# Early adjacency groups by single chunks, the split of q and k on GpSimd, and a last batch in three parts

### Which function is being tuned?

```python
Q = jnp.einsum('bnc,oc->bno', x, Wq) + bq
K = jnp.einsum('bnc,oc->bno', x, Wk) + bk
V = jnp.einsum('bnc,oc->bno', x, Wv)
score = jnp.einsum('bnc,bmc->bnm', Q, K)
score = jax.nn.softmax(score, axis=1)
score = jnp.einsum('bnm,mc->bnc', score, adj)
out = jnp.einsum('bnm,bmc->bnc', score, V)
x = _layernorm(x + out, axis=-1)
```

### What was edited?

Three adj groups instead of two are computed at the start, one 128-column chunk of each at a time, in tiles of their own that lie in the space of the probabilities. The projection of batch 0 moves into this stage, after chunk 6. ScalarE now copies the projection out of PSUM as full fp32 (qk_full), and GpSimd makes the high and the low part from that copy (VectorE for batch 0). TensorE may overwrite the projection's bank as soon as the copy is made. The last batch's columns are treated in parts of two, one and one chunks of 128 of each half, and ScalarE normalizes the first two of the three.

```diff
-EARLY_ADJ = 2
-PIECES = NCH // 2
-PIECE = EARLY_ADJ * 2 * P
+EARLY_ADJ = 3
+PIECE = EARLY_ADJ * P
+EARLY = NCH * PIECE
+PROJECT_AT = 6
...
+LAST_PARTS = (range(0, 2), range(2, 3), range(3, 4))
...
+        qk_full = sb("qk_full", [P, HALVES, BANK])
...
+        with ExitStack() as early_tiles:
+            early_raw, early_high, early_low = [
+                early_tiles.enter_context(nc.sbuf_tensor(name, [P, EARLY], dt))
+                for name, dt in (("early_raw", F32), ("early_high", F32R), ("early_low", F32R))]
+        probs = sb("probs", [P, 2, NCH, N])
...
 # TensorE, score()
                 if j == 2 and batch + 1 < B:
-                    pe.wait_ge(qk_split, (batch + 1) * HALVES + HALVES)
+                    pe.wait_ge(qk_copied, (batch + 1) * HALVES + HALVES)
...
 # TensorE, early_adj_times_x()
+                    if k == PROJECT_AT:
+                        pe.wait_ge(w_landed, 16)
+                        project(0)
...
             early_adj_times_x()
-            pe.wait_ge(w_landed, 16)
-            project(0)
-            adj_times_x(2)
-            group = 3
+            group = EARLY_ADJ
...
 # ScalarE
-            def round_qk(batch, h):
+            def copy_qk(batch, h):
                 act.wait_ge(projected, batch + 1)
-                if batch > 1:
-                    act.wait_ge(scores_ready, (batch - 1) * NCH)
-                nc.scalar.activation(qk_high[:, batch % 2, h, :], scores[0][:, h, :], ACT.Identity,
-                                     bias=bias[:, h:h + 1]).then_inc(qk_rounded, 1)
+                if batch > 0:
+                    act.wait_ge(qk_split, batch * HALVES)
+                nc.scalar.activation(qk_full[:, h, :], scores[0][:, h, :], ACT.Identity,
+                                     bias=bias[:, h:h + 1]).then_inc(qk_copied, 1)
...
 # VectorE
-            def split_qk(batch, h):
-                dve.wait_ge(qk_rounded, batch * HALVES + (h + 1))
-                nc.vector.scalar_tensor_tensor(
-                    out=qk_low[:, batch % 2, h, :], in0=scores[0][:, h, :], scalar=bias[:, h:h + 1],
-                    in1=bits(qk_high[:, batch % 2, h, :]), op0=ALU.add, op1=ALU.subtract).then_inc(qk_split, 1)
...
                 for j in SCORE_BURSTS[i]:
                     maximum(batch, j)
-                    if j == 0 and batch + 1 < B:
-                        for h in range(HALVES):
-                            split_qk(batch + 1, h)
...
 # GpSimd
+            def split_qk(batch):
+                par = batch % 2
+                for h in range(HALVES):
+                    pool.wait_ge(qk_copied, batch * HALVES + h + 1)
+                    if batch > 1 and h == 0:
+                        pool.wait_ge(scores_ready, (batch - 1) * NCH)
+                    nc.gpsimd.tensor_copy(qk_high[:, par, h, :], qk_full[:, h, :]).then_inc(qk_rounded, 1)
+                for h in range(HALVES):
+                    pool.wait_ge(qk_rounded, batch * HALVES + h + 1)
+                    nc.gpsimd.tensor_tensor(qk_low[:, par, h, :], qk_full[:, h, :], bits(qk_high[:, par, h, :]),
+                                            ALU.subtract).then_inc(qk_split, 1)
...
-            for group in range(EARLY_ADJ, NCH):
-                split_adj(group)
+            split_adj(3)
+            split_adj(4)
+            split_qk(1)
+            split_adj(5)
+            split_adj(6)
+            split_adj(7)
+            split_qk(2)
...
                 if b > 0:
                     center(b - 1)
                     normalize(b - 1)
+                if b + HEAD + 1 < B:
+                    split_qk(b + HEAD + 1)
```

More of the change, by code:

```diff
@@ L97, in gnn_resnorm_kernel @@
         rstd = sb("rstd", [P, NCH])
+        last_shift = sb("last_shift", [P, NCH])
         last_var_eps = sb("last_var_eps", [P, NCH])
@@ L103, in gnn_resnorm_kernel @@
         idle_mark = sb("idle_mark", [P, 2])
+        with ExitStack() as early_tiles:
[3 more added lines that the diff above has]
+        probs = sb("probs", [P, 2, NCH, N])
         scores = [pb(f"scores{i}", [P, HALVES, BANK]) for i in range(SCORE_BUFS)]
         acc = pb("acc", [P, 2, BANK])
-        last_into = (acc[:, LAST % 2, :], scores[1][:, 0, :])
+        last_into = (acc[:, LAST % 2, :], scores[1][:, 0, :], scores[1][:, 1, :])
+        last_mix_into = (scores[0][:, 0, :], scores[0][:, 1, :], scores[2][:, 0, :])
+        early_into = (acc[:, 0, :], acc[:, 1, :], scores[2][:, 0, :])
         w_landed = sem("w_landed")
@@ L115, in gnn_resnorm_kernel @@
         xn_landed = [sem(f"xn_landed{i}") for i in range(NCH)]
-        early_adj_landed = [sem(f"early_adj_landed{i}") for i in range(PIECES)]
+        early_adj_landed = [sem(f"early_adj_landed{i}") for i in range(NCH)]
         adj_landed = [sem(f"adj_landed{i}") for i in range(RAW_ADJ)]
@@ L131, in gnn_resnorm_kernel @@
         adj_rounded = sem("adj_rounded")
-        qk_rounded = sem("qk_rounded")
+        qk_copied = sem("qk_copied")
         exp_done = sem("exp_done")
@@ L144, in gnn_resnorm_kernel @@
         var_done = sem("var_done")
+        qk_rounded = sem("qk_rounded")
+        qk_split = sem("qk_split")
         constant_set = sem("constant_set")
@@ L163, in gnn_resnorm_kernel @@
         last_rstd_done = sem("last_rstd_done")
+        last_shifted = sem("last_shifted")
         last_centered = sem("last_centered")
-        last_normalized = sem("last_normalized")
+        last_normalized = [sem(f"last_normalized{i}") for i in range(len(LAST_PARTS))]
         BURSTS = len(AGG_BURSTS)
@@ L170, in rows, with piece, quarter, columns @@
             return slice(h * C, (h + 1) * C)
-        def piece(tile, i):
-            return tile[:, 0:EARLY_ADJ, :].rearrange("p g m -> p (g m)")[:, i * PIECE:(i + 1) * PIECE]
+        def piece(tile, k):
+            return tile[:, k * PIECE:(k + 1) * PIECE]
         def early(tile, group, k):
[L177 to L182, removed]
+            return piece(tile, k)[:, group * P:(group + 1) * P]
+        def quarter(part):
+            return slice(HALVES * part[0], HALVES * (part[-1] + 1))
+        def columns(part):
+            return slice(part[0] * P, (part[-1] + 1) * P)
         def buffer_of(j):
@@ L198, in load_xn, with load_early_adj, load_adj @@
                 sp.dma_start(x_nodes[:, k, :], xn[k]).then_inc(xn_landed[k], 16)
[L200 to L211, removed]
+            def load_early_adj(k):
+                sp.dma_start(piece(early_raw, k), adj_early[k]).then_inc(early_adj_landed[k], 16)
+            def load_adj(group):
+                n = group - EARLY_ADJ
+                if n >= RAW_ADJ:
+                    sp.wait_ge(adj_split, n - RAW_ADJ + 1)
+                sp.dma_start(adj_raw[:, n % RAW_ADJ, :], adjT[n]).then_inc(adj_landed[n % RAW_ADJ], 16)
             def double_k(batch):
@@ L226, in store @@
                 sp.dma_start(out[b], normed[:, :, :]).then_inc(out_stored, 16)
[L228 to L231, removed]
+            for k in range(NCH):
+                load_early_adj(k)
+                load_xn(k)
             sp.dma_start(weights[:, :], w_all).then_inc(w_landed, 16)
             load_x(0)
-            load_adj(2)
             load_adj(3)
+            load_adj(4)
             load_x(1)
-            load_adj(4)
+            load_adj(5)
+            load_adj(6)
             load_x(2)
             double_k(0)
-            load_adj(5)
-            load_adj(6)
+            load_adj(7)
             double_k(1)
             load_x(3)
-            load_adj(7)
             double_k(2)
@@ L253, in _ @@
             store(LAST - 1)
[L254 to L258, removed]
+            for i, part in enumerate(LAST_PARTS):
+                sp.wait_ge(last_normalized[i], 1)
+                sp.dma_start(out[LAST][:, columns(part)], y[:, quarter(part), :]).then_inc(out_stored, 16)
+            sp.wait_ge(out_stored, 16 * (LAST + len(LAST_PARTS)))
         @block.tensor
@@ L265, in project @@
                 if batch == 1:
-                    pe.wait_ge(qk_split, HALVES)
+                    pe.wait_ge(qk_copied, HALVES)
                 if batch > 1:
@@ L288, in score @@
                 if j == 2 and batch + 1 < B:
-                    pe.wait_ge(qk_split, (batch + 1) * HALVES + HALVES)
+                    pe.wait_ge(qk_copied, (batch + 1) * HALVES + HALVES)
                 elif j >= SCORE_BUFS:
                     pe.wait_ge(exp_done, batch * NCH + j + 1 - SCORE_BUFS)
+                elif j == 1 and batch == 0:
+                    pe.wait_ge(ax_copied, EARLY_ADJ)
                 elif batch > 0:
@@ L313, in product @@
                 def product(group, k, left, right, start=False, stop=False):
-                    return nc.tensor.matmul(acc[:, group, :], early(left, group, k), right[:, k, :],
+                    return nc.tensor.matmul(early_into[group], early(left, group, k), right[:, k, :],
                                             start=start, stop=stop)
@@ L325, in early_adj_times_x @@
```

(158 more changed lines are left out.)

25 lines of the change are left out of this document (11 added, 14 removed).

### What did one profiled run look like?

One profiled execution on the slowest core, in us unless ns is written; L12 is line 12 of the kernel. 1 busy time (PEld: TensorE's weight loads), 2 busy tenths in 40 slices (PEclk: granted clock), 3 DMA queues, 4 the chain that ended last, 5 costly groups with the idle time before them and its releaser, 6 DMA issues.

```text
span 180.6 us, 2804 instructions
## 1 busy us (share of the span) xinstructions
PE 173.5 (96%) x1044; PEld 102.3 (57%) x1044; DVE 126.2 (70%) x259; ACT 105.4 (58%) x176; POOL 54.2 (30%) x43
## 2 busy tenths in 40 slices
PE   7899999999999999999999999999999999999980
PEld 7587657787777764445446444543644544443750
DVE  1792527638273656869888888889888895994564
ACT  4670655456462709587586757858675665871130
POOL 1570852315050020020009006401800720458170
PEclk9999999999999999999999999999999999999998
DMA  5996477500024000600220350341024010010102
GB/s 188 349 405 249 108 221 194 177 0 0 4 60 116 0 0 4 153 23 0 61 59 0 118 114 4 104 98 30 0 91 89 0 64 0 0 58 0 62 19 99
DMA packets 7757, 14.99 MB, mean 83 GB/s; under 512 B 1088, under 2 KB 1472, under 8 KB 7744
## 3 DMA queue, kind: packets, MB, share of 16 engines
q1 hardware_dynamic: 7744, 14.82, 27.2%
HBM read 8.52 MB, written 2.10 MB: 59 GB/s over the span
## 4 chain that ended last, share of the span: by engine, by line
PE 76%; DVE 12%; DMA 4%; ACT 3%; SPq 2%; issue 1%; ACTq 0%; DVEq 0%
PE scores L301 22%; PE acc L365 22%; PE acc L347 6%; DVE neg_max L544 5%; PE acc L348 5%; PE acc L352 5%; PE acc L314 5%; PE scores L272 4%; PE acc L391 4%; DVE qk_low L534 3%; ACT probs L465 3%; DMA x_nodes<-xn 3%; DMA k_low<-qk_low 2%; PE acc L375 2%; PE scores L375 1%
## 5 line engine op out<-in xcount | busy, mean ns | idle before, releaser
L465 ACT ACTIVATE probs<-scores,neg_max 128x1024 f32<-128x1024 f32 x64 | 71.3, 1114 | 38.9 <-DVE neg_max L544 38.9
L544 DVE TENSOR_REDUCE neg_max<-scores 128x1 f32<-128x1024 f32 x64 | 75.2, 1218 | 16.9 <-PE scores L301 16.9
L365 PE MATMUL acc<-probs,ax_scaled 128*64 128x512 f32 x224 | 51.9, 598 | 0.0
L658 POOL TENSOR_TENSOR ax_scaled<-ax,recip 128x512 f32<-128x512 f32 x7 | 7.3, 1042 | 82.1 <-DVE recip L557 68.8
L301 PE MATMUL scores<-qk_high 64*128 64x512 f32 x64 | 30.0, 468 | 0.2
L301 PE MATMUL scores<-qk_high,k_high 64*128 64x512 f32 x64 | 29.9, 468 | 0.1
L365 PEld LDWEIGHTS acc<-probs,ax_scaled 128*64 128x64 f32 x224 | 14.7, 136 | 25.9 <-issue 25.5
L301 PE MATMUL scores<-qk_high,qk_low 64*128 64x512 f32 x64 | 25.0, 390 | 0.0
L301 PE MATMUL scores<-qk_high,k_low 64*128 64x512 f32 x64 | 25.0, 390 | 0.0
L301 PE MATMUL scores<-qk_low,qk_high 64*128 64x512 f32 x64 | 24.9, 389 | 0.0
L301 PE MATMUL scores<-qk_low,k_high 64*128 64x512 f32 x64 | 24.9, 389 | 0.0
(11 more groups left out here) (60 smaller groups left out, 230.8 us busy)
## 6 DMA issues: line engine op xcount, KB each, us to landing
adj_raw<-adjT SPq DMA_DIRECT2D x6, 512.0 KB, 4.6
x_nodes<-xn SPq DMA_DIRECT2D x8, 256.0 KB, 4.9
x_half<-xT SPq DMA_DIRECT2D x8, 256.0 KB, 2.9
k_high<-qk_high SPq DMA_DIRECT2D x16, 128.0 KB, 2.3
k_low<-qk_low SPq DMA_DIRECT2D x16, 128.0 KB, 2.3
out<-normed SPq DMA_DIRECT2D x7, 256.0 KB, 2.1
adj_raw<-adj_early SPq DMA_DIRECT2D x4, 256.0 KB, 4.5
out<-y SPq DMA_DIRECT2D x2, 128.0 KB, 1.7
```

The costliest lines, as they stand in the source:

```text
L365: last = nc.tensor.matmul(acc[rows(h), b % 2, :], ax_scaled[:, b % 2, j, :], probs[:, b % 2, j, h * BANK:(h + 1) * BANK], start=(j == 0), ...
L465: nc.scalar.activation(probs[:, par, j, :], buffer_of(j)[:, :, :].rearrange("p h m -> p (h m)"), ACT.Exp, bias=neg_max[:, par, j:j + 1], a ...
L544: nc.vector.tensor_reduce(neg_max[:, batch % 2, j:j + 1], buffer_of(j)[:, :, :].rearrange("p h m -> p (h m)"), AX_X, ALU.max, negate=True) ...
L658: nc.gpsimd.tensor_tensor(ax_scaled[:, b % 2, :, :], ax[:, :, b * C:(b + 1) * C], recip[:, b % 2, :].unsqueeze(2).broadcast_to([P, NCH, C] ...
```

### How long did it take before?

| what | before |
|---|---|
| time, median of 3 runs | 182.65 us (182.13 to 183.76) |
| profiled execution, its own time | 182.62 us |
| span of its trace | 180.6 us |
| granted TensorE clock, mean | 0.997 |
| PE busy | 173.5 us (96%) |
| DVE busy | 126.2 us (70%) |
| ACT busy | 105.4 us (58%) |
| POOL busy | 54.2 us (30%) |
| shares of the chain that ended last | PE 76%, DVE 12%, DMA 4%, ACT 3% |
| VectorE on the last half of the last batch | 2.50 us (175.93 to 178.43) |

### Faster or slower?

Run time went up by 18.1%.

| what | before | after |
|---|---|---|
| time, median | 182.81 us (182.13 to 183.76, 4 runs) | 216.14 us (214.94 to 216.90, 4 runs) |
| ratio to before | | 1.181, 95% interval 1.173 to 1.190 |
| span of the trace | 180.6 us | 214.9 us |
| granted TensorE clock, mean | 0.997 | 0.935 |
| PE busy | 173.5 us (96%) | 182.0 us (85%) |

The kernel is 18% slower. From the page after: the span, the busy times, and the granted clock in 40 slices.

The account below looks back on a forecast made before the run. It took TensorE, nearly full and then waiting for GpSimd's late low part of the doubled k, as the bound: 182.65 + 21.4 for the late batches - 1 at the end = about 203 us, range 195 to 210.

Parts of the forecast that it names:

- the period of a late batch: Steady stretch, one batch's first scores to the next's: 13.5 to normalize's end, 4.2 split, 2.85 transfers, 20.5 us against 15.52.
- 1.4 was forecast: First late batch, no normalize before its split: doubled k ready at 87.2 against 85.82 us, 1.4 more.
- 5.0 more for each of four batches: Steady stretch: TensorE's wait for the late doubled k lengthens each of four batch periods by 5.0 us.
- 20.4 was forecast: Whole kernel: net loss from 21.4 us more at the late batches less about 1 at the end.
- 21.4 was forecast: TensorE's waits for the doubled k: 5.0 us more for each of four batches plus 1.4 at the first late one.
- zero at the start: Start: three groups per chunk fill TensorE better, but the first doubled k has no 24 products to hide behind; counted zero.
- 1 us gained at the end: End: a last part of half the size shortens VectorE's last 2.50 us stretch by about 1 us (estimate).
- VectorE's freed time brings little: Steady stretch: GpSimd's divide follows VectorE's maxima, which await TensorE's delivery at 90.86, so freed VectorE time brings little forward.
- The other side of the forecast: GpSimd's late split fits into the gap, only gains stay, about 180 us; faster by over 1% was given 0.05.

### Why was the prediction right in its mechanism and wrong in its size?

**The cause.** The change is slower because GpSimd makes the low part of k behind divide, center and normalize of the same pass, so that the doubled k lands about 5 us after TensorE could start the next batch's scores. With the split moved to the front of GpSimd's pass, and nothing else altered, the kernel took 185.65 us in place of 216.14; with this part alone on the old kernel it took 219.28. Not the added GpSimd work but its place in a queue that is worked off in order is what costs: in the changed kernel the split started at 102.21, as normalize ended (101.22 + 1.04). The Trainium skill, in "TensorE: Matmul & The Clock Gate", section "Architectural detail: the array is 16× 32×32, not 1× 128×128", says that "GPSIMD is per-Q7 strict FIFO", that is, each of GpSimd's cores works off its queue first in, first out; the trace agrees, with the split directly behind normalize.

**Right: the period of a late batch.** Forecast was, from a batch's first scores to the next batch's, 13.5 us to the end of normalize, 4.2 for the split and 2.85 for the transfers, 20.5 in all against 15.5 before. The first such period, from batch 3 to 4, was 20.38, made of 13.7, 3.6 and 3.07: the copies were cheaper than I put them (0.58 us against 0.8), the way of the transfers longer. At batch 3, whose split stands behind a divide alone, 0.81 was lost where 1.4 was forecast.

**Wrong: 5.0 more for each of four batches.** This step took TensorE's speed as given while it made TensorE idle for 5 us a period. After each such wait the granted clock was near its lower level of 1.2 GHz (0.56 over 7.1 us behind the wait that ended at 108.9), and the first products of a score took 0.79 us instead of 0.50. Periods two to four were 23.25, 23.05 and 22.36 us, and the last batch had the slow stretch too. In the two traces the loss is 34.3 us where 20.4 was forecast; 8.9 of the 13.9 between them are the lower clock, the largest term of the miss. With 20 useless products put into each wait the clock stayed at 1.00, all four periods were 20.3 to 20.5, and the time fell from 216.14 to 207.33. The Trainium skill describes this, in "TensorE: Matmul & The Clock Gate", section "HAM oscillation — how this bites in real kernels": in a loop that waits for a transfer in every pass, TensorE starts each pass at the low clock. The trace agrees: 1.5 to 2.9 us were lost behind each wait of 4.9 to 6.0.

The waits themselves came to 22.6 us where 21.4 was forecast. The forecast took 15.5 us as the period before for all four batches, but the last was 14.45, and the low part of k for batch 6 landed about 1.1 us late.

**Wrong: zero at the start.** The forecast saw that the first doubled k no longer has a group of 24 products to hide behind, and counted this as nothing. It cost 1.88 us in the trace: TensorE stood 2.82 us for the first doubled k. For comparison, the low part of q and k in the timeline of VectorE before (start us, duration us, engine, line, operation, count, idle before):

```profile
19.73 1.41 DVE L534 SCALAR_TENSOR_TENSOR qk_low<-scores,weights,qk_high 128x512 fp32r<-128x512 f32 x2 [0.79 <-ACT qk_high L455]
```

The first scores in the chain of waits before (start us, us, what):

```profile
25.74 1.65 PE scores L301 x12
```

With the old start and the late split the first scores came 3.31 us later (29.05 against 25.74), so the new early stage is not needed for a late start. VectorE used to make the low part in one operation from PSUM; it now casts and subtracts within SBUF, and these operations dragged while GpSimd split adj groups (with the old start a cast of 0.41 us took 1.81, in the changed kernel one of 0.42 took 1.37). In the changed kernel the projection, which now stands inside the early stage, also ends 1.2 us later (20.10 against 18.90). That these two delay the start is read from the timelines; no run took them away alone.

**Wrong in sign, small: 1 us gained at the end.** Forecast was that a last part of half the size saves VectorE about 1 us. VectorE's stretch on it did fall, from 2.50 to 1.92 us (210.33 to 212.25), but the end is 0.92 us longer. Chain of waits after, near the end (start us, us, what):

```profile
208.33 0.28 ACT agg L524
208.61 1.32 ACT y L535 x4
209.92 0.10 ACT last_deviation L529
...
210.05 0.18 DVE last_rstd L669
...
210.65 0.36 DVE stats L657 x2
```

ScalarE's four normalizing operations for the first part now stand in its queue in front of the square root for the second, which VectorE waited for (0.58 us idle before its reciprocal). With GpSimd's split moved to the front the end was 0.88 longer as well, so it is not an effect of the slow stretches behind the waits. What makes it longer is read from the traces, not tested alone.

**Right: VectorE's freed time brings little.** GpSimd's divide did not come forward (8.99 us after the batch's first scores, 8.72 before). With the wait gone the period was 15.18 against 15.52 us, 0.34 a batch: TensorE was already nearly full. The other side of the forecast, 180 us if the split is not in the way, would have missed as well: with the split in front the kernel took 185.65, since the start and the end lost where they were to gain.

### What carries over to other kernels?

Work that is moved to an idle engine must be placed in that engine's queue by when its result is needed, not by how much time the engine has; the same four operations cost 30 us at the back of GpSimd's pass, and at its front nothing in the steady stretch. When a change makes TensorE wait for several us in every pass, add to the wait the slow stretch behind it, here 9 us on 22.6 us of waits. A gain on an engine that is not the limit (here 1.3 us of VectorE per batch) shrinks to the little idle time that the limiting engine had.

### What did the runs show of the hardware that was not expected?

The length of TensorE's wait alone did not tell whether the lower clock followed. In the changed kernel 2.82 us without work before the first score left the clock at 1.00 (28 to 32 us); with the split in front 2.38 us at the same place were followed by 0.57 (28.4 to 32.4). With the split between divide and center a wait of 2.59 us was followed by 0.56, and 2.46 at the start and 2.17 later by 1.00. Behind every wait of 4.9 to 6.0 us in the changed kernel the clock was 0.50 or 0.51 over the next 3.5 us.

VectorE's operations between SBUF tiles were held up by GpSimd's of the same time: the cast 1.81 us against 0.41, the subtraction 2.77 against 0.69, and in the changed kernel a cast that began at 20.93 took 1.37 and ended 0.28 us behind GpSimd's split. In the three other kernels with the new start this cast took 0.87 to 1.02 us, and each time it ended 0.29 us behind that split. In the kernel before, the operation that read one input from PSUM took 1.41 us for two beside the same GpSimd work, 0.7 each. The Trainium skill's page "SBUF — State Buffer", section "Who interferes with whom", says that the two engines share one pair of ports: a VectorE instruction with two inputs in SBUF contends there with a GpSimd one that reads SBUF, and beside a VectorE instruction in a two-port mode, which a cast can enter, the engine that issued first holds the pair for the whole instruction and the other is blocked. The trace agrees, with the cast and the subtraction held until GpSimd was done and the operation on PSUM not.
